# Cross-attention and feed-forward kernel: the first feed-forward product moves between the queries and the output projection, and two others move up

## The chip, the cores and the metric

The kernel runs on one core of a Trainium2 chip. The metric is the device time of one execution in microseconds (us); less is better. The core's engines run side by side, each through its own list of instructions in a fixed order, and wait for one another on semaphores: TensorE (PE; its weight loads are shown apart as PEld), VectorE (DVE), ScalarE (ACT), GpSimd (POOL) and SyncE (SP), which issues most transfers.

## The reference

For x of shape (4, 2048, 512) and a context of shape (4, 128, 384) in float32 it computes one cross-attention layer and one feed-forward layer, each with a residual:

```
q = layernorm(x) @ w_q + b_q;  k = ctx @ w_k + b_k;  v = ctx @ w_v + b_v      # 16 heads of 32
weights = softmax(q k^T / sqrt(32));  out = weights @ v
x = x + out @ w_o + b_o
h = layernorm(x)
x = x + sqrt((h @ cos(theta + theta_noise))**2 + (h @ sin(phi + phi_noise))**2)
```

## The kernel before, in words

The 8192 rows of x are cut into 32 tiles of 256 rows (two halves of 128, called w = 0 and 1). Weights, keys and values are prepared once. Every float32 matrix is split into a high and a low part, and a product of such matrices is three matmuls for each of four slices of the inner dimension, so twelve (`product3`, L846).

The work is pipelined over tiles: in step s the loop handles the attention of tile s, the queries and score maxima of tile s+1 (`q_tile`), the first normalisation of tile s+2 (`t1`) and the feed-forward of tile s-1 (`ffn`). Each engine's list is written out by hand, step after step, so the order in the code is the order in which an engine works, and a `wait` holds up all that stands behind it on that engine. Steps run from -2 to 33. All four kinds of work are there in steps 1 to 29, and step 30 lacks only t1.

TensorE's list in a full step is: scores and values of tile s with the queries of tile s+1 between them; output projection 0 (rows of half 0) and 1; eight products for the score maxima (L947), which need the high part of the queries; four feed-forward products, numbered 0 to 3 (cosine and sine weights for half 0, then for half 1); the transposes of the row maxima (L1014); the transposes of t1's normalised tile (L964, wait for `xn1_ready`); the first scores of the next tile (L886); and the transposes of tile s's second normalised tile (L964 too, wait for `xn2_ready`).

Products land in the four banks of `gen`, which are shared: the queries use banks 0 and 1, the output projections 2 and 3, the transposed maxima 2, the transposes of t1 banks 0 and 1, those of tile s banks 0 and 3. `FFN_BANK` gives the banks of the four feed-forward products.

The other engines' lists in such a step are the same before and after the change. ScalarE: the high part of the queries (L570), the issue of the load of x (L534, which waits until the result of tile s-2, whose place x takes, is stored), square 0 of the feed-forward (L511), the negated maxima (L591), square 1, the masked keys for the next maxima (L602), square 2, the high part of t1's transposes (L522), exponentials, square 3, the high part of tile s's transposes. VectorE: the parts of the attention (the last is L731), the low part of the queries (L763), residual 0 (L695, x plus output projection 0), its statistics, two maxima (L702), residual 1, six maxima with the statistics of residual 1 between them, the statistics of the new x (L689), the normalisation of t1 (L672), the low part of t1's transposes (L718), the normalisation of tile s (L672 again). GpSimd: the addition of the feed-forward's result to x (L419), the inverse deviations (L412, L414), the addition of the bias row to t1 (L436).

Of the kernel before, what the change touches and what calls it, by code (L numbers as in the profile page):

```python
# [32 lines left out]
SUB = T // P  # L33
NT = NB * LQ // T
FT = D // P
# [17 lines left out]
CONSTS = 5  # L53
STACK_CONSTS = 2

Q_BANK, WO_BANK, FFN_BANK, MAXT_BANK, TR1_BANK, TR2_BANK = (0, 1), (2, 3), (0, 1, 3, 2), 2, (0, 1), (0, 3)
V_BANK = (2, 3, 2, 3)
EXP_LN_SET = "natural_log_exp_and_others"
ANGLE_TILES = 2 * FT
# [32 lines left out]
def wait(eng, sem, tile, per, n):  # L92

    if tile.c * per + n > 0:
        eng.wait_ge(sem, min(tile.c * per + n, NT * per))


def is_step(s, c):
    return s.c == c
# [19 lines left out]
def xattn_ffn(nc, x, ctx_768, w_q, b_q, w_k, b_k, w_v, b_v, w_o, b_o, theta, phi, theta_noise, phi_noise, out):  # L119
    with ExitStack() as stack:  # L120
# [6 lines left out]
        def sem(name):  # L127
            return stack.enter_context(nc.semaphore(name))
# [125 lines left out]
        x2_ready = sem("x2_ready")  # L254
        tr2_mm = sem("tr2_mm")
        xt2_hi = sem("xt2_hi")
        xt2_ready = sem("xt2_ready")
        ffn_mm = sem("ffn_mm")
        sq_done = sem("sq_done")
# [581 lines left out]
        def _(pe):  # L841
            def product3(out_, left, right, k_tiles=range(FT)):

                for f in k_tiles:
                    for n, (a, b) in enumerate(((0, 0), (0, 1), (1, 0))):
                        last = pe.matmul(out_, left(a, f), right(b, f), start=(f == 0 and n == 0),  # L846
                                         stop=(f == FT - 1 and n == 2))
                return last
# [27 lines left out]
            def step(s):  # L876
                q_tile, t1, ffn = s + 1, s + 2, s + -1
# [63 lines left out]
                def scores_for_max(some):  # L941

                    for i in some:
                        w, g = i // NG, i % NG
                        if i >= 4:
                            wait(pe, max_ready, q_tile, SUB * NG, i - 3)
                        pe.matmul(smax_bank(i), qt[:, 0, g, P * w:P * (w + 1)],  # L947
                                  kmask[:, g].rearrange("p j k -> p (j k)"), start=True, stop=True).then_inc(smax_mm, 1)

                def feed_forward(u, k_tiles=range(FT)):  # L950
                    w, weights = u // 2, wsin if u % 2 else wcos
                    if is_step(ffn, 0) and u < 2:
                        pe.wait_ge(trig_lo, FT * (u + 1))
                    last = product3(gen[:, FFN_BANK[u], :], lambda a, f: xt2[:, a, f, P * w:P * (w + 1)],
                                    lambda b, f: weights[:, b, f], k_tiles)
                    if FT - 1 in k_tiles:
                        last.then_inc(ffn_mm, 1)
# [9 lines left out]
                def output_projection(w):  # L967

                    product3(gen[:, WO_BANK[w], :], lambda a, f: att_t[:, a, f, P * w:P * (w + 1)],
                             lambda b, f: wo[:, b, f]).then_inc(wo_mm, 1)  # L970

                if ffn.exists and not q_tile.exists:
                    wait(pe, xt2_ready, ffn, 2, 2)
                    wait(pe, sq_done, s + -2, 2 * SUB, 2 * SUB)
                    feed_forward(0)
                    feed_forward(1)
                if s.exists:
                    if is_step(s, 0):  # L980
# [5 lines left out]
                if q_tile.exists:  # L986
# [3 lines left out]
                    wait(pe, exp_done, s, PAIRS, PAIRS)  # L990
                    scores_for_max(range(4))
                if s.exists:
                    output_projection(1)
                if is_step(s, FIRST + 1):
                    v_product(2)
# [1 line left out]
                    scores_for_max(range(4, 6))  # L997
                    wait(pe, q_ready, q_tile, 2, 2)
                if ffn.exists and q_tile.exists:
                    wait(pe, xt2_ready, ffn, 2, 2)  # L1000
                    feed_forward(0)
                if q_tile.exists:
                    scores_for_max(range(6, SUB * NG))
                if is_step(s, FIRST + 1):
                    v_product(3)
                    pe.wait_ge(v_ready, 3)
                if ffn.exists and q_tile.exists:
                    feed_forward(1, range(FT - 1))

                if q_tile.exists:  # L1010
                    wait(pe, max_ready, q_tile, SUB * NG, SUB * NG)
# [2 lines left out]
                        last = pe.transpose(gen[0:NH, MAXT_BANK, P * w:P * (w + 1)], rowmax[:, w], ident[:])  # L1014
                    last.then_inc(maxt_mm, 1)
                if ffn.exists and q_tile.exists:
                    feed_forward(1, range(FT - 1, FT))
                if ffn.exists:
                    wait(pe, x2_ready, s, SUB, SUB)
                    feed_forward(2)  # L1020
                if is_step(s, FIRST):
                    pe.wait_ge(ktlo_ready, 2)
# [11 lines left out]
                if s.exists:  # L1034
# [4 lines left out]
                    transposes(1, TR2_BANK, tr2_mm)  # L1039

            steps(step)


# [23 lines left out]
```

## Time and profile before

| what | value |
|---|---|
| time, median of 3 runs | 1160.04 us (1159.07 to 1160.74) |
| the profiled execution's own time | 1162.34 us, its span 1160.5 us |
| TensorE matmul, busy | 1096.6 us, 94% of the span |
| TensorE weight loads, busy | 859.3 us, 74% |
| VectorE, busy | 825.9 us, 71% |
| ScalarE, busy | 644.8 us, 56% |
| GpSimd, busy | 284.1 us, 24% |
| mean granted clock of TensorE | 0.98 of full speed |

The profile is that of one execution. Busy times of engines overlap, and matmuls are pipelined, so a busy TensorE is not one at its peak: where TensorE waits is better read from the weight loads, which follow each other closely in a full stretch. The share of the chain of work that ended last that lies on TensorE is 76%.

### The profile page before, as it was taken

What the parts mean: (1) busy time and instruction counts of PE and PEld (TensorE: products, weight loads), DVE (VectorE), ACT (ScalarE), POOL (GpSimd) and SP (SyncE); (2) the same over time, 40 slices, a digit from 0 to 9 for tenths busy, and PEclk for the clock granted to TensorE, in tenths of its full rate; (3) what the DMA queues carried; (4) which work ended last, traced back from release to release, by engine and by line L of the source; (5) the groups of instructions that cost most, each with busy time, mean ns of one, the idle gap of its engine ahead of it and who ended that gap; (6) DMA issues with size and microseconds to landing.
All of it is one profiled execution on the core that took longest, in us unless ns stands there. A gap on an engine that the chain in (4) does not pass through costs nothing.

```text
span 1160.5 us, 19757 instructions
## 1 busy us (share of the span) xinstructions
PE 1096.6 (94%) x7292; PEld 859.3 (74%) x7292; DVE 825.9 (71%) x1714; ACT 644.8 (56%) x1178; POOL 284.1 (24%) x304
## 2 busy tenths in 40 slices
PE   4767999999999999999999999999999999999997
PEld 2445877777777777777777777787777777777775
DVE  5796677777777776777777677677777777777653
ACT  3355455666555556655555666555566655555642
POOL 6483121222122112212211221222122212212211
PEclk8877999999999999999999999999999999999999
DMA  6932333222333331233333223333322233333210
GB/s 226 219 99 47 74 92 92 75 56 54 92 92 92 92 89 55 51 82 92 92 92 92 66 53 68 92 92 92 92 76 53 56 92 92 92 92 84 56 45 36
DMA packets 35550, 98.01 MB, mean 84 GB/s; under 512 B 9344, under 2 KB 10368, under 8 KB 35072
## 3 DMA queue, kind: packets, MB, share of 16 engines
q1 hardware_dynamic: 30992, 80.51, 26.5%
q10 hardware_dynamic: 4464, 16.25, 5.5%
q8 instruction: 58, 0.95, 0.4%
q14 instruction: 36, 0.29, 0.1%
HBM read 25.96 MB, written 16.78 MB: 37 GB/s over the span
## 4 chain that ended last, share of the span: by engine, by line
PE 76%; DVE 15%; ACT 3%; DMA 2%; issue 2%; POOL 1%; SPq 0%; POOLq 0%; ACTq 0%
PE gen L846 51%; PE values_sums L896 9%; PE scores L886 6%; DVE att_t L731 6%; PE gen L964 5%; PE scores L947 2%; PE values_sums L947 2%; DVE att L740 2%; DVE att_t L727 2%; DVE rden L744 2%; ACT rden L503 1%; DMA xres<-in_x_dram 1%; DVE att L748 1%; ACT rden L498 1%; DMA kstack<-att_t 1%
## 5 line engine op out<-in xcount | busy, mean ns | idle before, releaser
L511 ACT ACTIVATE squares<-gen 128x512 f32<-128x512 f32 x128 | 76.5, 598 | 343.1 <-PE gen L846 339.7
L846 PE MATMUL gen<-wo,att_t 128*128 128x512 f32 x768 | 193.9, 401 | 16.8 <-DVE att_t L731 16.8
L846 PEld LDWEIGHTS gen<-xt,wq 128*128 128x128 f32 x1536 | 186.0, 188 | 26.3 <-issue 26.3
L846 PE MATMUL gen<-xt,wq 128*128 128x256 f32 x1536 | 199.1, 285 | 0.0
L846 PE MATMUL gen<-wsin,xt 128*128 128x512 f32 x768 | 196.4, 399 | 0.0
L846 PE MATMUL gen<-wcos,xt 128*128 128x512 f32 x768 | 189.9, 396 | 2.5 <-DVE xt L718 1.7
L846 PEld LDWEIGHTS gen<-wo,att_t 128*128 128x128 f32 x768 | 142.6, 189 | 55.0 <-DVE att_t L731 20.7
L419 POOL TENSOR_TENSOR xres<-xres,squares 128x512 f32<-128x512 f32 x62 | 83.8, 1373 | 388.5 <-ACT squares L559 388.5
L846 PEld LDWEIGHTS gen<-wcos,xt 128*128 128x128 f32 x768 | 144.0, 188 | 38.2 <-DVE xt L718 2.0
L846 PEld LDWEIGHTS gen<-wsin,xt 128*128 128x128 f32 x768 | 140.0, 188 | 30.1
L493 ACT ACTIVATE probs<-scores 128x512 f32<-128x512 f32 x256 | 139.0, 599 | 18.4 <-PE scores L886 17.9
L412 POOL TENSOR_TENSOR vareps<-meanvar,eps 128x2 f32<-128x2 f32 x64 | 21.2, 331 | 443.2 <-DVE meanvar L683 443.2
L718 DVE TENSOR_TENSOR xt<-gen,xt 128x512 fp32r<-128x512 f32 x128 | 85.0, 685 | 52.3 <-ACT xt L522 52.0
L740 DVE TENSOR_TENSOR att<-values_sums,rden 128x256 f32<-128x256 f32 x128 | 54.1, 422 | 79.8 <-ACT rden L503 42.5
L886 PE MATMUL scores<-qstack,kstack 97*128 97x256 f32 x512 | 92.7, 304 | 2.9 <-DMA qstack<-negmax 2.6
L695 DVE TENSOR_TENSOR xres<-gen,xres 128x512 f32<-128x512 f32 x64 | 44.2, 691 | 71.9 <-PE gen L846 71.9
L672 DVE TENSOR_SCALAR xn<-xres,meanvar,rstd 128x512 f32<-128x512 f32 x128 | 69.8, 586 | 34.3 <-POOL rstd L414 34.3
L731 DVE TENSOR_TENSOR att_t<-att,att_t 128x256 fp32r<-128x256 f32 x128 | 86.5, 676 | 1.1
L886 PEld LDWEIGHTS scores<-qstack,kstack 97*128 97x128 f32 x512 | 71.3, 195 | 18.1 <-ACT probs L493 13.4
L896 PE MATMUL values_sums<-probs,v_sb 128*32 128x256 f32 x1024 | 83.0, 396 | 1.8 <-DVE att L748 1.8
L602 ACT ACTIVATE kmask<-kstack 32x512 fp32r<-32x512 f32 x128 | 80.2, 627 | 6.6 <-DMA kstack<-att_t 5.5
L702 DVE TENSOR_REDUCE rowmax<-values_sums 128x4 f32<-128x512 f32 x128 | 82.0, 683 | 0.0
(107 smaller groups left out, 1476.8 us busy)
## 6 DMA issues: line engine op xcount, KB each, us to landing
qstack<-qt SPq DMA_DIRECT2D x384, 128.0 KB, 5.0
xres<-in_x_dram ACTq DMA_DIRECT2D x31, 512.0 KB, 6.2
out_dram<-xres SPq DMA_DIRECT2D x31, 512.0 KB, 2.9
kstack<-att_t SPq DMA_DIRECT2D x8, 256.0 KB, 9.0
probs<-in_L_xattn_w_q_dram SPq DMA_DIRECT2D x1, 1024.0 KB, 7.2
probs<-in_L_xattn_w_o_dram SPq DMA_DIRECT2D x1, 1024.0 KB, 5.5
kstack<-xt SPq DMA_DIRECT2D x4, 256.0 KB, 10.1
probs<-in_ctx_dram SPq DMA_DIRECT2D x1, 768.0 KB, 4.6
```

Source lines behind the costliest of these rows:

```text
L419: pool.tensor_tensor(xres[:, done.batch, w], xres[:, done.batch, w], sq_real[:, w], ALU.add).then_inc(result_ready, 1)
L493: act.activation(probs[:, k % 4], scores[:, k % 2], ACT.Exp, scale=SCALE).then_inc(exp_done, 1)
L511: act.activation(sq_imag if u % 2 else sq_real[:, u // 2], gen[:, FFN_BANK[u], :], ACT.Square).then_inc(sq_done, 1)
L602: last = act.activation(kmask[HD * j:HD * (j + 1), :, j, :], kstack[0:HD, j, :, t1.batch, :].bitcast(F32), ACT.Copy)
L672: last = dve.tensor_scalar(xn[:, part, w], xres[:, tile.batch, w], meanvar[:, r, 0:1], rstd[:, r:r + 1], ALU.subtract, ALU.mult)
L702: dve.tensor_reduce(rowmax[:, w].rearrange("p (j g) -> p g j", g=NG)[:, g], smax_bank(i).rearrange("p (j k) -> p j k", j=HG), AX.X, ALU.ma ...
L718: dve.tensor_tensor(xt[:, 1, 2 * k:2 * k + 2].rearrange("p f t -> p (f t)"), gen[:, banks[k], :], xt[:, 0, 2 * k:2 * k + 2].rearrange("p f ...
L731: dve.tensor_tensor(att_t[:, 1, g], att[:, g % 2], att_t[:, 0, g].bitcast(F32), ALU.subtract).then_inc(att_ready, 1)
L740: dve.tensor_tensor(a, values_sums[:, g % 2, 1], r, ALU.mult).then_inc(newton_a, 1)
L846: last = pe.matmul(out_, left(a, f), right(b, f), start=(f == 0 and n == 0), stop=(f == FT - 1 and n == 2))
L886: last = pe.matmul(scores[:, k % 2, i], kstack[0:KROWS, j0 + i, g, tile.batch], qstack[0:KROWS, j0 + i, g], start=True, stop=True)
L896: last = pe.matmul(values_sums[HD * j:HD * (j + 1), g % 2, part], ones[:] if part else v_sb[:, s.batch, HD * h:HD * (h + 1)], probs[:, (2 ...
```

## The change

Feed-forward product 0 moves on TensorE from between the maxima products to a place between the queries and output projection 0. Its bank changes from 0 to 3, which output projection 1 uses as well, so that one now waits until the square has read product 0. Product 1 takes the place that product 0 had, and product 2 takes that of product 1, with the transposes of the maxima before its last three matmuls. Product 3 stays. In the last two steps, which have no queries, the order of the products stays and only the bank changes.

```diff
-Q_BANK, WO_BANK, FFN_BANK, MAXT_BANK, TR1_BANK, TR2_BANK = (0, 1), (2, 3), (0, 1, 3, 2), 2, (0, 1), (0, 3)
+Q_BANK, WO_BANK, FFN_BANK, MAXT_BANK, TR1_BANK, TR2_BANK = (0, 1), (2, 3), (3, 1, 3, 2), 2, (0, 1), (0, 3)
...
-                if ffn.exists and not q_tile.exists:
+                if ffn.exists:
                     wait(pe, xt2_ready, ffn, 2, 2)
                     wait(pe, sq_done, s + -2, 2 * SUB, 2 * SUB)
+                    wait(pe, x2_ready, s + -1, SUB, SUB)
                     feed_forward(0)
+                if ffn.exists and not q_tile.exists:
                     feed_forward(1)
...
                 if s.exists:
+                    wait(pe, sq_done, ffn, 2 * SUB, 1)
                     output_projection(1)
...
                 if ffn.exists and q_tile.exists:
-                    wait(pe, xt2_ready, ffn, 2, 2)
-                    feed_forward(0)
+                    feed_forward(1)
                 if q_tile.exists:
                     scores_for_max(range(6, SUB * NG))
...
                 if ffn.exists and q_tile.exists:
-                    feed_forward(1, range(FT - 1))
+                    wait(pe, x2_ready, s, SUB, SUB)
+                    feed_forward(2, range(FT - 1))
...
                 if ffn.exists and q_tile.exists:
-                    feed_forward(1, range(FT - 1, FT))
-                if ffn.exists:
+                    feed_forward(2, range(FT - 1, FT))
+                if ffn.exists and not q_tile.exists:
                     wait(pe, x2_ready, s, SUB, SUB)
+                    wait(pe, sq_done, ffn, 2 * SUB, 1)
                     feed_forward(2)
```

TensorE's list before, in a full step from the end of the queries (`xt,wq`) to the first transposes of a normalised tile. Products with `wo` are the output projections, with `wcos` feed-forward 0 and 2, with `wsin` 1 and 3; `kmask` marks the maxima products and `rowmax` the transposes of the maxima.

```order
L846 MATMUL gen<-xt,wq 128x256 x36
L846 MATMUL gen<-wo,att_t 128x512 x12
L947 MATMUL scores<-kmask,qt 128x512 x2
L947 MATMUL values_sums<-kmask,qt 128x512 x2
L846 MATMUL gen<-wo,att_t 128x512 x12
L947 MATMUL scores<-kmask,qt 128x512 x2
L846 MATMUL gen<-wcos,xt 128x512 x12
L947 MATMUL values_sums<-kmask,qt 128x512 x2
L846 MATMUL gen<-wsin,xt 128x512 x9
L1014 MATMUL gen<-ident,rowmax 16x128 x2
L846 MATMUL gen<-wsin,xt 128x512 x3
L846 MATMUL gen<-wcos,xt 128x512 x12
```

One product, that with `wcos`, stands between the maxima products of output projection 1 and the last two maxima, and the transposes of the maxima come after two output projections, one whole product and nine matmuls of another.

The same stretch of TensorE's list now (the changed file's lines are three further down at the transposes of the maxima):

```order
L846 MATMUL gen<-xt,wq 128x256 x36
L846 MATMUL gen<-wcos,xt 128x512 x12
L846 MATMUL gen<-wo,att_t 128x512 x12
L947 MATMUL scores<-kmask,qt 128x512 x2
L947 MATMUL values_sums<-kmask,qt 128x512 x2
L846 MATMUL gen<-wo,att_t 128x512 x12
L947 MATMUL scores<-kmask,qt 128x512 x2
L846 MATMUL gen<-wsin,xt 128x512 x12
L947 MATMUL values_sums<-kmask,qt 128x512 x2
L846 MATMUL gen<-wcos,xt 128x512 x9
L1017 MATMUL gen<-ident,rowmax 16x128 x2
L846 MATMUL gen<-wcos,xt 128x512 x3
```

The product with `wcos` now follows the queries, and the transposes of the maxima come after two output projections, two whole products and nine matmuls of a third; behind them only three matmuls are left where fifteen were.

ScalarE's list, the same before and now, from the load of x on, with the semaphores that each instruction waits for. Output projection 1 now waits for the first of the two rows `squares<-gen`:

```order
L534 DMA xres<-in_x_dram 128x1024 [waits out_stored2]
L511 ACTIVATE squares<-gen 128x512 [waits result_ready,ffn_mm]
L591 ACTIVATE negmax<-gen 16x256 [waits negmax_loaded,maxt_mm]
L511 ACTIVATE squares<-gen 128x512 [waits sum_ready,ffn_mm]
L602 ACTIVATE kmask<-kstack 32x4x128 [waits smax_mm]
L602 ACTIVATE kmask<-kstack 32x4x128 x3
L511 ACTIVATE squares<-gen 128x512 [waits ffn_mm]
L522 ACTIVATE xt<-gen 128x512 [waits tr1_mm,q_mm]
```

Nothing moved here: the square that frees bank 3 stands behind a load that waits for a store, and everything from the negated maxima to the high part of t1's transposes stands behind the transposes of the maxima.

## Rows read from the trace of the kernel before

**Rows 1.** Granted clock of TensorE in 40 equal slices of the span, in tenths.

```profile
PEclk8877999999999999999999999999999999999999
```

**Rows 2.** Waits: engine, line <- releaser: total us, times, longest us.

```profile
PEld gen L846 <- DVE att_t L731: 20.7, 29, 0.8
...
PEld gen L964 <- DVE xn L672: 7.3, 5, 2.6
```

**Rows 3.** Timeline, weight loads: start us, us, what, count [idle before <- releaser].

```profile
289.03 2.63 PEld L846 LDWEIGHTS gen<-wo,att_t 128*128 128x128 f32 x12 [0.71 <-DVE att_t L731]
...
292.63 2.75 PEld L846 LDWEIGHTS gen<-wo,att_t 128*128 128x128 f32 x12
...
295.90 2.75 PEld L846 LDWEIGHTS gen<-wcos,xt 128*128 128x128 f32 x12
...
298.69 0.42 PEld L947 LDWEIGHTS values_sums<-kmask,qt 128*128 128x128 f32 x2
...
322.64 2.40 PEld L846 LDWEIGHTS gen<-wo,att_t 128*128 128x128 f32 x11 [0.71 <-DVE att_t L731]
```

**Rows 4.** Timeline, same step: VectorE up to t1's transposes.

```profile
295.86 0.69 DVE L695 TENSOR_TENSOR xres<-gen,xres 128x512 f32<-128x512 f32 x1 [1.05 <-PE gen L846]
...
300.65 1.28 DVE L689 BATCH_NORM_STATS2 stats<-xres 128x6 f32<-128x512 f32 x2
...
303.36 1.00 DVE L672 TENSOR_SCALAR xn<-xres,meanvar,rstd 128x512 f32<-128x512 f32 x2 [1.16 <-POOL rstd L414]
...
304.99 1.03 PEld L964 LDWEIGHTS gen<-ident,xn 128*128 128x128 f32 x8
```

**Rows 5.** Timeline, same step: ScalarE, and VectorE's low part.

```profile
293.03 0.33 ACTq L534 DMA_DIRECT2D xres<-in_x_dram  x1
...
302.62 0.60 ACT L511 ACTIVATE squares<-gen 128x512 f32<-128x512 f32 x1 [0.34 <-PE gen L846]
...
306.17 1.08 ACT L522 ACTIVATE xt<-gen 128x512 fp32r<-128x512 f32 x2
...
306.80 1.29 DVE L718 TENSOR_TENSOR xt<-gen,xt 128x512 fp32r<-128x512 f32 x2 [1.70 <-ACT xt L522]
```

**Rows 6.** Timeline, GpSimd's additions and the second normalisation, in two steps.

```profile
305.88 2.54 POOL L436 TENSOR_TENSOR xres<-xres,bo_row 128x512 f32<-128x512 f32 x2
...
306.46 2.65 PEld L846 LDWEIGHTS gen<-wsin,xt 128*128 128x128 f32 x12
...
308.00 1.16 DVE L672 TENSOR_SCALAR xn<-xres,meanvar,rstd 128x512 f32<-128x512 f32 x2
309.22 0.96 PEld L964 LDWEIGHTS gen<-ident,xn 128*128 128x128 f32 x8
...
507.70 2.54 POOL L436 TENSOR_TENSOR xres<-xres,bo_row 128x512 f32<-128x512 f32 x2
...
509.53 1.46 DVE L672 TENSOR_SCALAR xn<-xres,meanvar,rstd 128x512 f32<-128x512 f32 x2
...
511.04 1.09 PE L964 MATMUL gen<-ident,xn 128*128 128x128 f32 x8
...
524.36 2.63 PEld L846 LDWEIGHTS gen<-wo,att_t 128*128 128x128 f32 x12 [0.71 <-DVE att_t L731]
```

**Rows 7.** Last step with queries: the maxima's transfer is issued, the next scores start.

```profile
1109.02 0.52 SPq L356 DMA_DIRECT2D qstack<-negmax  x1
...
1111.69 0.65 PEld L886 LDWEIGHTS scores<-qstack,kstack 97*128 97x128 f32 x4
```

**Rows 8.** That transfer in all steps: time from its issue to its landing.

```profile
DMA to landing us min/median/max: 2.1/2.1/5.1
```

**Rows 9.** Stretches: busy us of PE, PEld, DVE, ACT, POOL (counts), clock, DMA share, GB/s.

```profile
95.00:100.00 5.00, 1.56 (x4) 0.47 (x4) 5.00 (x9) 1.57 (x3) 0.00 (x0) 0.75 0.00 0
1140.00:1145.00 5.00, 3.26 (x19) 2.58 (x18) 1.89 (x3) 2.52 (x4) 1.16 (x1) 1.00 0.00 0
```

**Rows 10.** Timeline, transposes of a normalised tile soon after the first of these stretches.

```profile
101.91 1.97 PE L964 MATMUL gen<-ident,xn 128*128 128x128 f32 x8 [2.12 <-DVE xn L672]
```

## The prediction

> **What bounds the kernel now.** I read the granted clock first: it is at its upper level from the fifth of forty slices to the last whole one [rows 1], so nearly all of the run is one repeated step. The list of waits then says where TensorE still stands idle in it: 29 times before the output projection, because VectorE has not finished the last low part of the attention (L731), and five times before transposes, because a normalised tile (L672) is late [rows 2]. The other waits of that list belong to engines that wait for TensorE. So I took one step in order of time, the one whose first output projection loads weights at 289.03 us. The next such load comes at 322.64: a step takes 33.61 us [rows 3]. In it the weight loads run one behind the other except for 0.71 us before 289.03. TensorE bounds the step, but the reader should look at how closely two results of VectorE run behind it. I call the transposes of tile s+2 (they wait for `xn1_ready`) A, and those of tile s (`xn2_ready`) B. A's tile is ready at 303.36 + 1.00 = 304.36 and A starts at 304.99, so it has 0.63 us to spare [rows 4]. B's tile is ready at 308.00 + 1.16 = 309.16, the product ahead of B has loaded its last weights at 306.46 + 2.65 = 309.11, and B starts at 309.22 [rows 6]. There nothing is to spare.
>
> **The change, part by part.** No instruction is added or removed, on TensorE or elsewhere; what moves is one product of twelve matmuls, and waits on it.
>
> *The filled wait.* The first feed-forward product needs nothing that is made late in the step: its input was completed before the last of the queries, and its new bank, the third, was last read by a residual of the step before. So it starts where the queries end and the 0.71 us of idle time goes, 29 times [rows 2, 3].
>
> *The pushed work.* The same product takes 2.79 us (295.90 to 298.69 [rows 3]). Behind it now stand output projection 0, four maxima products, output projection 1 and all of the maxima products. Up to the end of the maxima the order holds one more product than before: products two and three follow into the places of one and two. So everything from output projection 0 to the transposes of the maxima comes 2.79 - 0.71 = 2.08 us later, measured from the end of the queries. Only A and what follows it would come earlier on TensorE, by 0.71, if nothing held it.
>
> *The new waits.* Output projection 1 uses the bank that the first square on ScalarE has to read first. ScalarE reaches that square after it has issued the load of x at 293.03, which itself waits for a store; 0.33 for the issue and 0.60 for a square give 293.96 [rows 5]. Output projection 1 would load weights at 292.63 + 2.08 = 294.71 [rows 3], so 0.75 us is left and I cost the wait at nothing. If that cover were gone, every further microsecond would delay the maxima, the residual and all that follows. The waits for the residuals of this step come a product after them and cost nothing. Store and loads of x stay where they are on their queues; the transfer of the maxima is issued 2.08 later with its data.
>
> *Where it lands, first on VectorE.* VectorE works in a fixed order. It waits for output projection 1 (1.05 us before 295.86), then runs without a wait through residual, maxima and the statistics of the next x at 300.65 to A's tile at 304.36 [rows 4]. All of it moves by 2.08, since its only idle time is spent waiting for the very products that moved. A's tile is ready at 306.44 and A starts at 306.50 (0.06 after, as B now does [rows 6]), while TensorE is there at 304.99 - 0.71 = 304.28. **A new wait of 2.2 us stands there in place of the 0.71.** A starts 1.51 later than before.
>
> *Then on ScalarE.* It runs from the negated maxima to the high part of A's transposes without a gap but one, the 0.34 us for which it waits for the second product [rows 5]. That product is now long done, so the chain moves by 2.08 - 0.34 = 1.74: the high part starts at 307.91 instead of 306.17. VectorE takes the low part, now at 306.80, at 308.54, and B's normalisation, now at 308.00, at 309.74 [rows 5, 6].
>
> *Then against GpSimd.* The additions of the bias row (L436) run at 305.88 to 308.42, and B's normalisation ends 0.74 after them; in the step where they end at 510.24 it starts when 0.71 us of them is left, and ends at 510.99, which is 0.75 after them [rows 6]. Its start does not set its end; the end of GpSimd's work does. That work follows A's tile, so it moves by the whole 2.08 and ends at 310.50. B's tile is then ready at 310.50 + 0.74 = 311.24 and B starts at 311.30, again 2.08 later than now. TensorE would be there at 306.50 + 4.12 = 310.62 (4.12 is from A's start at 304.99 to 309.11 [rows 4, 6]), so it waits 0.7 us. Without the block the tile would be ready at 309.74 + 1.00, B at 310.80, 1.58 later than now. I take 2.08, since both kinds of step end on GpSimd, and keep 1.58 for the range.
>
> The Trainium skill, SBUF — State Buffer, section "Who interferes with whom", says that VectorE and GpSimd share a pair of ports as an exclusive lock, and that the one that comes second stands still for the other's whole instruction. By that rule the shift at B is 2.08, and by overlap without a lock it would be 1.58; the two ends 0.74 and 0.75 after GpSimd's agree with the lock.
>
> *The rest of the step* hangs on B: from B to the next output projection it is 322.64 - 309.22 = 13.42 us, and 524.36 - 511.04 = 13.32 in a step in which B started late [rows 3, 6]. I give 0.10 back.
>
> **The sum.** 28 steps have the wait now filled and also an A: 28 x (2.08 - 0.10) = 55.4. The first step with a feed-forward product has no such wait (29 waits, 30 steps), so it loses 2.79 - 0.10 = 2.7. The last of the 30 has no A; there the scores start at 1111.69, and the transfer of the maxima, issued at 1109.02, lands 2.1 later. With 2.08 more that is 1113.20, a loss of 1.5 [rows 7, 8]. In the two steps after it the order is as before and only a bank changes, with a whole product (2.79) to cover a square of 0.60: nothing. Together 55.4 + 2.7 + 1.5 = 59.6 us. On the profiled execution's own 1162.3 that is 1221.9; it stood 2.3 above the median of the runs shown, so from 1160.0 I expect **1219.6 us**, 5% slower.
>
> Bounds: without GpSimd's block 28 x 1.48 + 4.2 = 45.6, so 1206; I go down to 1202 for another 0.1 given back per step (2.8). At the other end the 0.71 is not won, because something else holds the first product at the end of the queries: 28 x 2.69 + 2.7 + 1.5 = 79.5, so 1240. I see no such thing in the rows and stay by 2.08.
>
> **The rivals.**
> - *The shift is absorbed (faster).* If VectorE's results had 2.08 us or more to spare at A and B, only the filled wait would count: 29 x 0.71 = 20.6, so 1139. For it speaks that VectorE and ScalarE both have idle time in the step; against it, that this idle time is waiting for the moved products, and that the spare is 0.63 at A and nothing at B [rows 4, 6]. It decides at 0.63 us of shift. Chance 3%, and 2% for a shift that dies out so that no change can be measured.
> - *The first square comes too late.* If the store lands 2 us later than now, output projection 1 waits 2 - 0.75 = 1.25 us more a step: 28 x 1.25 = 35, so 1255. Against it speaks that nothing ahead of the store moves. 4%.
> - *The clock falls.* From 95 to 100 us TensorE was busy for 1.56 of 5 us and the mean clock was 0.75, and soon after eight transposes took 1.97 us, against 1.09 at the upper level (2.4 GHz; the lower is 1.2) [rows 6, 9, 10]. If the 2.2 us wait brought the lower level each time, A alone would take 0.88 more: 28 x 0.88 = 25, so 1244 at least. Against it: late in the run TensorE was busy for 3.26 of 5 us and the clock stayed at 1.00 [rows 9]. 4%. The Trainium skill, TensorE: Matmul & The Clock Gate, part 1, says that the clock follows how busy TensorE has lately been; by that rule a wait put into a full stretch could cost more than itself, and the rows of the stretch at 1140 us show one that did not.
>
> **How the numbers follow.** The chain through A and B has 87%, and 1202 to 1240 are its ends. The rivals that this leaves out have 13% on both sides together, so it is the range. What a measurement of this kernel can tell from no change is about 0.2%, 2.3 us. Faster 3%, no change 2%, slower 95%.
>
> **What the next profile would show.** If I am right: no wait of TensorE before the output projection any more, and instead some 29 waits for the normalised tile of about 2 us before A and up to 0.7 before B; a step of 35.6 us; the first square directly behind the load of x, with output projection 1 not waiting; ScalarE's long wait no longer before the first square but before the negated maxima; the clock at its upper level. Wrong would be: a wait before output projection 1 (the second rival), transposes of about 2 us for eight (the third), A starting earlier than 1.5 us after its present place (the first), or B's tile ready well before 0.74 us behind GpSimd's additions (the lower bound).

## The result and the profile after

The changed kernel takes 1234.24 us (median of 4 runs, 1232.28 to 1236.09) against 1159.55 us before (1158.56 to 1160.74): a ratio of 1.0643, 95% interval 1.0622 to 1.0665. It is 74.7 us slower where 59.6 were forecast, and its time lies inside the range. The two profiled executions differ by 71.0 us in their spans (1231.5 and 1160.5).

The waits after, in the same view as [rows 2] (engine, line <- releaser: total us, times, longest us):

```profile
ACT negmax L591 <- PE gen L1017: 306.0, 31, 12.0
...
ACT squares L511 <- DMA out_dram<-xres: 98.4, 28, 5.4
PEld gen L964 <- DVE xn L672: 86.5, 48, 2.6
...
PEld gen L846 <- ACT squares L511: 5.4, 4, 1.6
```

The wait for the attention, 20.7 us in [rows 2], is gone. In its place the transposes wait for a normalised tile, 86.5 us where it was 7.3. ScalarE's long wait now stands before the negated maxima, and the first square waits for a store. The last line was not forecast: four times output projection 1 waits for that square.

One step after, in order of time, from the moved product (`wcos` at 368.86) to the next step's; it answers to [rows 3 to 6]. A is at 387.05 and B at 391.84:

```profile
368.86 2.63 PEld L846 LDWEIGHTS gen<-wcos,xt 128*128 128x128 f32 x12
...
370.77 0.34 SPq L332 DMA_DIRECT2D out_dram<-xres  x1
...
371.53 2.76 PEld L846 LDWEIGHTS gen<-wo,att_t 128*128 128x128 f32 x12
...
373.64 0.33 ACTq L534 DMA_DIRECT2D xres<-in_x_dram  x1
374.08 0.60 ACT L511 ACTIVATE squares<-gen 128x512 f32<-128x512 f32 x1 [3.26 <-DMA out_dram<-xres]
...
375.26 2.75 PEld L846 LDWEIGHTS gen<-wo,att_t 128*128 128x128 f32 x12
...
385.99 1.00 DVE L672 TENSOR_SCALAR xn<-xres,meanvar,rstd 128x512 f32<-128x512 f32 x2 [1.15 <-POOL rstd L414]
...
387.05 0.86 PEld L964 LDWEIGHTS gen<-ident,xn 128*128 128x128 f32 x8 [2.27 <-DVE xn L672]
...
388.35 1.08 ACT L522 ACTIVATE xt<-gen 128x512 fp32r<-128x512 f32 x2
388.51 2.54 POOL L436 TENSOR_TENSOR xres<-xres,bo_row 128x512 f32<-128x512 f32 x2
...
390.18 1.61 DVE L672 TENSOR_SCALAR xn<-xres,meanvar,rstd 128x512 f32<-128x512 f32 x2
...
391.84 0.86 PEld L964 LDWEIGHTS gen<-ident,xn 128*128 128x128 f32 x8 [0.85 <-DVE xn L672]
...
404.33 1.72 PEld L846 LDWEIGHTS gen<-wcos,xt 128*128 128x128 f32 x8
```

The reader sees the forecast chain: no idle time before the product, 2.27 us before A, 0.85 before B, and the second normalisation, 1.61 us long, ends at 391.79, which is 0.74 after GpSimd's additions (391.05). The step takes 35.47 us.

Not every step does. Between the transposes of the maxima of successive steps, 13 of 29 distances are 35.50 to 35.53 us and 12 are 36.40 to 36.45. The other four, 36.47, 36.66, 36.98 and 37.57, hold the waits for the square. Two stretches of equal length around A, first in a short step, then in a long one (busy us of PE, PEld, DVE, ACT, POOL, then granted clock):

```profile
386.00:392.00 6.00, 4.54 (x25) 3.64 (x26) 4.54 (x9) 4.90 (x9) 3.67 (x4) 1.00 0.01 3
566.00:572.00 6.00, 5.52 (x23) 4.84 (x24) 3.94 (x8) 3.81 (x7) 3.65 (x4) 0.72 0.00 0
```

And the long step's timeline from A on, TensorE's matmuls and the loads of B:

```profile
566.48 1.47 PE L964 MATMUL gen<-ident,xn 128*128 128x128 f32 x8 [1.84 <-DVE xn L672]
...
568.61 3.80 PE L846 MATMUL gen<-wsin,xt 128*128 128x512 f32 x12
...
572.02 1.02 PEld L964 LDWEIGHTS gen<-ident,xn 128*128 128x128 f32 x8
```

The mean clock is 0.72 in this stretch: it fell to its lower level after the wait at A. The last product before B takes 3.80 us instead of 2.97, and B no longer waits for its tile; TensorE itself is late. The wait at A is the same in all 29 steps, 1.84 or 1.85 us on the matmuls. In 13 of them the lower clock sets in 0.3 to 1.5 us after A's start.

The late square, in another step: store, load of x, square and output projection 1:

```profile
513.74 0.34 SPq L332 DMA_DIRECT2D out_dram<-xres  x1
...
518.21 0.34 ACTq L534 DMA_DIRECT2D xres<-in_x_dram  x1
...
518.65 0.60 ACT L511 ACTIVATE squares<-gen 128x512 f32<-128x512 f32 x1 [4.86 <-DMA out_dram<-xres]
...
519.30 2.63 PEld L846 LDWEIGHTS gen<-wo,att_t 128*128 128x128 f32 x12 [1.11 <-ACT squares L511]
```

The load was issued 4.47 us after the store, where 373.64 - 370.77 = 2.87 is usual, and output projection 1 stood 1.11 us on the weight loads.

So the account of the 29 distances is 29 x (35.51 - 33.61) = 55.1 for the chain, 13 falls of the clock at 36.42 - 35.51 = 0.91, which is 11.8, and 4.7 for the late squares (0.96, 1.15, 1.15 and 1.47). That is 71.6 of the 71.7 by which they grew. Ahead of them the changed kernel's execution is 1.6 us shorter, behind them 0.9 us longer, which makes the 71.0 us of the spans.

### The profile page after: what moved, and what is told of

Its sections match the earlier page's. It is cut to its first block, busy times and chain, and to the rows that moved or that the text cites. A ratio compares the mean times of both kernels' runs of the same rounds, so it can differ in the third digit from the quotient of the medians.

```text
span 1231.5 us, 19760 instructions
## 1 busy us (share of the span) xinstructions
PE 1122.8 (91%) x7292; PEld 871.2 (71%) x7292; DVE 835.2 (68%) x1714; ACT 642.2 (52%) x1178; POOL 285.4 (23%) x304
## 4 chain that ended last, share of the span: by engine, by line
PE 68%; DVE 13%; ACT 7%; POOL 5%; DMA 3%; issue 3%; SPq 1%; ACTq 0%; POOLq 0%
PE gen L846 46%; PE values_sums L896 10%; PE scores L886 5%; PE gen L964 4%; DVE rowmax L702 4%; ACT kmask L602 3%; DVE xn L672 3%; DVE xt L718 2%; PE values_sums L947 2%; PE scores L947 2%; DMA out_dram<-xres 2%; ACT squares L511 1%; DVE stats L689 1%; POOL xres L419 1%; ACT xt L522 1%
## 5 line engine op out<-in xcount | busy, mean ns | idle before, releaser
L846 PE MATMUL gen<-wsin,xt 128*128 128x512 f32 x768 | 204.5, 418 | 0.0
L846 PE MATMUL gen<-wcos,xt 128*128 128x512 f32 x768 | 196.6, 399 | 2.5 <-DVE xt L718 1.7
L846 PE MATMUL gen<-wo,att_t 128*128 128x512 f32 x768 | 190.1, 396 | 3.7 <-ACT squares L511 3.6
L846 PEld LDWEIGHTS gen<-wsin,xt 128*128 128x128 f32 x768 | 154.4, 204 | 36.0
L591 ACT ACTIVATE negmax<-gen 16x256 fp32r<-16x256 f32 x32 | 11.9, 373 | 306.0 <-PE gen L1017 306.0
L846 PEld LDWEIGHTS gen<-wcos,xt 128*128 128x128 f32 x768 | 139.8, 188 | 33.7 <-DVE xt L718 2.0
L964 PE MATMUL gen<-ident,xn 128*128 128x128 f32 x512 | 75.3, 294 | 65.9 <-DVE xn L672 65.9
L964 PEld LDWEIGHTS gen<-ident,xn 128*128 128x128 f32 x512 | 60.6, 149 | 89.1 <-DVE xn L672 86.5
L672 DVE TENSOR_SCALAR xn<-xres,meanvar,rstd 128x512 f32<-128x512 f32 x128 | 81.5, 678 | 34.3 <-POOL rstd L414 34.3
L886 PE MATMUL scores<-qstack,kstack 97*128 97x256 f32 x512 | 97.3, 315 | 3.8 <-issue 2.1
```

The source lines that it names most:

```text
L672: last = dve.tensor_scalar(xn[:, part, w], xres[:, tile.batch, w], meanvar[:, r, 0:1], rstd[:, r:r + 1], ALU.subtract, ALU.mult)
L886: last = pe.matmul(scores[:, k % 2, i], kstack[0:KROWS, j0 + i, g, tile.batch], qstack[0:KROWS, j0 + i, g], start=True, stop=True)
L964: last = pe.transpose(gen[:, banks[k], at:at + P], xn[:, part, w, P * f:P * (f + 1)], ident[:])
```

## The experiments

The theory after the result: output projection 0 starts a product later, VectorE's tile for A and GpSimd's additions come later by as much, and two of the rivals add to it in some steps, the clock and the square. Each ratio is to runs of the kernel before that were measured beside it.

**The order without the shared bank.** Output projection 1 goes to bank 0, and the wait for the square moves behind it:

```diff
-Q_BANK, WO_BANK, FFN_BANK, MAXT_BANK, TR1_BANK, TR2_BANK = (0, 1), (2, 3), (3, 1, 3, 2), 2, (0, 1), (0, 3)
+Q_BANK, WO_BANK, FFN_BANK, MAXT_BANK, TR1_BANK, TR2_BANK = (0, 1), (2, 0), (3, 1, 3, 2), 2, (0, 1), (0, 3)
...
-                    wait(pe, sq_done, ffn, 2 * SUB, 1)
+                    wait(pe, q_ready, q_tile, 2, 2)
                     output_projection(1)
...
                     wait(pe, x2_ready, s, SUB, SUB)
+                    wait(pe, sq_done, ffn, 2 * SUB, 1)
                     feed_forward(2, range(FT - 1))
```

> The changed kernel, but output projection 1 uses bank 0 (it waits for the low part of the queries instead of the first square). Theory (VectorE's results come late because output projection 0 starts 2.08 us later): only the four waits for the first square go, 5.4 us of weight-load idle in all, so about 1229 to 1231 us, a ratio to before of about 1.060. Rival (sharing the third bank with output projection 1 is what costs): back to 1160 to 1175 us, a ratio under 1.015.

Measured: 1229.97 us, 1.0594 (1.0577 to 1.0612), some 5 us less than the full change. Its trace has no wait of an output projection for ScalarE, though three of its stores land late as well, and steps of 35.5 and 36.4 us alternate as before. Sharing the third bank costs 4.7 us in four steps and nothing in the others.

**The wait at A filled.** Nine matmuls that nobody reads stand before A:

```diff
+                    if ffn.exists:
+                        for i in range(9):
+                            pe.matmul(gen[:, 0, :], xt2[:, 0, i % FT, 0:P], wcos[:, 0, i % FT], start=(i == 0), stop=(i == 8))
                     wait(pe, xn1_ready, t1, 1, 1)
```

> The changed kernel with nine more matmuls, whose result nobody reads, on TensorE ahead of transposes A, where it now waits 2.28 us. Theory (in 14 steps the granted clock falls to its lower level after that wait, which adds 0.9 us each): the clock stays at 1.00, all steps take about 35.5 us, and 12 to 13 us are won back although work was added: about 1221 us, ratio 1.053. Rival (the longer steps of 36.4 us have another cause, a transfer for one): no gain, 1234 us, ratio 1.064 or more.

Measured: 1223.22 us, 1.0539 (1.0523 to 1.0555): 1.04% of the time before, 12 us, won by adding work. The stretch from 200 to 1200 us, and one step, the nine loads (L1030) and A:

```profile
200.00:1200.00 1000.00, 981.82 (x6532) 774.13 (x6531) 691.32 (x1448) 540.96 (x999) 201.67 (x222) 1.00 0.28 73
```

```profile
561.52 2.05 PEld L1030 LDWEIGHTS gen<-wcos,xt 128*128 128x128 f32 x9
563.75 0.90 PEld L964 LDWEIGHTS gen<-ident,xn 128*128 128x128 f32 x8 [0.17 <-DVE xn L672]
```

The same stretch of the changed kernel has a clock of 0.98; here it is 1.00, and no step of 36.4 us is left; 25 take 35.5 us, and four, with a late store, 36.7 to 37.0. That the longer steps come from the clock, and the clock from the idle time at A, is shown.

**GpSimd's additions moved.** The addition of the bias row to tile s+2 is made at the start of step s+1 instead of in step s:

```diff
+                if q_tile.exists:
+                    wait(pool, xn1_ready, q_tile, 1, 1)
+                    for w in range(SUB):
+                        last = pool.tensor_tensor(xres[:, q_tile.batch, w], xres[:, q_tile.batch, w], bo_row[:], ALU.add)
+                    last.then_inc(xb_ready, 1)
                 if new.exists:
                     inverse_deviation(new, 0, stats1_ready, vareps1_ready, rstd1_ready, xn1_ready)
...
-                    wait(pool, xn1_ready, new, 1, 1)
-                    for w in range(SUB):
-                        last = pool.tensor_tensor(xres[:, new.batch, w], xres[:, new.batch, w], bo_row[:], ALU.add)
-                    last.then_inc(xb_ready, 1)
```

> The changed kernel with GpSimd's addition of the bias row moved to the start of the next step, so that it no longer runs beside the normalisation of tile s. Theory (that normalisation stands still until GpSimd's instruction has ended): it takes 1.00 us instead of 1.62, transposes B start 0.6 us earlier, 28 x 0.6 = 17 us less: about 1217 us, ratio 1.050. Rival (they merely run side by side and ScalarE's high part sets the start of B): no change, 1234 us, ratio 1.064.

Measured: 1219.24 us, 1.0497 (1.0472 to 1.0521), 15 us less, or 17 by the ratios. Second normalisation and B in one step:

```profile
562.16 0.99 DVE L672 TENSOR_SCALAR xn<-xres,meanvar,rstd 128x512 f32<-128x512 f32 x2
563.21 0.86 PEld L964 LDWEIGHTS gen<-ident,xn 128*128 128x128 f32 x8 [0.23 <-DVE xn L672]
```

The normalisation takes 0.99 us instead of 1.61, and the short steps 34.91 us instead of 35.51. GpSimd's block is real and worth 0.6 us in a short step. In the steps in which the clock falls it is worth nothing: they take 36.4 us as before, since TensorE itself is late there. So the 29 distances are only 11.4 us shorter, and the rest of the gain lies ahead of them; that it came out near the 17 us expected, which counted 0.6 in every step, is in part chance.

**Only the first product moved.** The kernel before, with the whole first product ahead of output projection 0; the second and third stay where they were, the first uses bank 3 as in the full change, and output projection 1 uses bank 0 (`EARLY` is 4 here; it is 1 and 2 further down):

```diff
-                if ffn.exists and not q_tile.exists:
+                if ffn.exists:
                     wait(pe, xt2_ready, ffn, 2, 2)
                     wait(pe, sq_done, s + -2, 2 * SUB, 2 * SUB)
-                    feed_forward(0)
+                    wait(pe, x2_ready, s + -1, SUB, SUB)
+                    feed_forward(0, range(EARLY if q_tile.exists else FT))
+                if ffn.exists and not q_tile.exists:
...
-                if ffn.exists and q_tile.exists:
-                    wait(pe, xt2_ready, ffn, 2, 2)
-                    feed_forward(0)
+                if ffn.exists and q_tile.exists and EARLY < FT:
+                    feed_forward(0, range(EARLY, FT))
```

> The kernel before with the whole first feed-forward product moved between queries and output projection 0, but the second and third left in their old places (output projection 1 in bank 0, so no wait for the square). Theory (what costs is that output projection 0 starts 2.08 us later): nearly the loss of the full change, 1210 to 1232 us, ratio 1.045 to 1.062; TensorE now waits about 2 us before the transposes of the maxima instead of before A. Rival (what costs is that the second and third product moved ahead of the transposes of the maxima): 1150 to 1170 us, ratio about 1.00.

Measured: 1219.03 us, 1.0503 (1.0483 to 1.0523). Every step takes 35.50 to 35.55 us, the short step of the full change. TensorE now waits for the maxima too: in one step, before the last two maxima products (where the view names no releaser, only `issue`), their transposes, A and B; then the wait at the transposes in total, and the clock:

```profile
559.72 0.19 PEld L948 LDWEIGHTS values_sums<-kmask,qt 128*128 128x128 f32 x1 [1.41 <-issue]
560.26 0.19 PEld L948 LDWEIGHTS values_sums<-kmask,qt 128*128 128x128 f32 x1 [0.35 <-DVE rowmax L703]
...
563.24 0.10 PEld L1017 LDWEIGHTS gen<-ident,rowmax 128*16 128x16 f32 x2 [0.82 <-DVE rowmax L703]
...
566.87 0.91 PEld L965 LDWEIGHTS gen<-ident,xn 128*128 128x128 f32 x8 [0.17 <-DVE xn L673]
...
571.67 0.86 PEld L965 LDWEIGHTS gen<-ident,xn 128*128 128x128 f32 x8 [0.83 <-DVE xn L673]
```

```profile
PEld gen L1017 <- DVE rowmax L703: 27.2, 31, 2.8
```

```profile
200.00:1150.00 950.00, 901.24 (x6052) 693.31 (x6051) 673.92 (x1393) 524.93 (x965) 194.38 (x214) 1.00 0.30 75
```

The wait before the transposes of the maxima is 0.8 us, not the 2 us expected; more of it stands before the last two maxima products. So the late start of output projection 0 alone makes the step of 35.5 us. The moves of the second and third product add nothing to that step, but they gather TensorE's wait at A, where the clock then falls; with the wait in smaller pieces it does not. With the same banks in both, the run with these moves (own bank, above) is at 1.0594 and this one at 1.0503, some 10 us apart, near the 11.8 of the account.

**A part of the product moved: three or six of twelve matmuls.** The same edit with `EARLY` 1 and 2.

> The kernel before with only the first three of the product's twelve matmuls (0.70 us) between queries and output projection 0, the other nine in the old place; output projection 1 in bank 0. Theory (the loss is the delay of output projection 0, and B has nothing to spare): the wait of 0.71 us is filled and output projection 0 starts when it did; A starts up to 0.57 us earlier, B when it did, since VectorE sets it: 1155 to 1161 us, ratio 0.996 to 1.001. Rival (TensorE's order bounds the step, so each filled wait is won): 29 x 0.71 = 20 us less, 1139 us, ratio 0.982.

> As the run with three matmuls, but with six of twelve (1.40 us) between queries and output projection 0. Theory: output projection 0 starts 1.40 - 0.71 = 0.69 us later and B with it, 29 x 0.6 to 0.69 = 17 to 20 us more: 1175 to 1180 us, ratio 1.015 to 1.018. Rival (there is slack of a microsecond or so and the loss begins beyond it): 1160 us, ratio 1.00.

Measured: three matmuls 1157.74 us, 0.9976 (0.9961 to 0.9991); six 1177.80 us, 1.0138 (1.0122 to 1.0154). The steps take 33.51 and 34.14 us, against 33.61 with none and 35.53 with twelve. Six to twelve is 1.39 us more of step for six matmuls more, as long as they take: each one that does not fit the wait is paid in full. With three, here the fill, output projection 0, A and B of neighbouring steps:

```profile
301.28 0.91 PEld L965 LDWEIGHTS gen<-ident,xn 128*128 128x128 f32 x8 [0.17 <-DVE xn L673]
...
302.75 2.54 POOL L437 TENSOR_TENSOR xres<-xres,bo_row 128x512 f32<-128x512 f32 x2
...
304.17 1.86 DVE L673 TENSOR_SCALAR xn<-xres,meanvar,rstd 128x512 f32<-128x512 f32 x2
306.08 0.86 PEld L965 LDWEIGHTS gen<-ident,xn 128*128 128x128 f32 x8 [0.80 <-DVE xn L673]
...
318.61 0.53 PEld L847 LDWEIGHTS gen<-wcos,xt 128*128 128x128 f32 x3
...
319.40 2.63 PEld L847 LDWEIGHTS gen<-wo,att_t 128*128 128x128 f32 x12 [0.25 <-DVE att_t L732]
```

The wait before output projection 0 is down to 0.25 us, and 0.80 us of wait stands before B, where the normalisation again ends 0.74 after GpSimd (306.03 and 305.29). The idle time went from one place to another.

**The additions moved, in the kernel before, and both together.** The edit on GpSimd alone, then with three matmuls in the wait:

> The kernel before, with GpSimd's addition of the bias row moved to the start of the next step and nothing else. Theory: B's tile is then ready 0.16 to 0.46 us earlier, but TensorE itself comes to B only at 0.05 to 0.1 us before the present start: 1155 to 1160 us, ratio 0.996 to 1.00. Rival (GpSimd's block is what bounds the step before): 0.16 to 0.46 a step, 5 to 13 us less, 1147 to 1155 us, ratio 0.989 to 0.996.

> Both: three matmuls in the wait before output projection 0, and the addition of the bias row moved to the start of the next step. Theory (B has two limits that lie 0.1 us apart, TensorE's order and GpSimd's block, so only both together win): A about 0.57 us earlier, B about 0.6 us earlier, 29 x 0.6 = 17 us less: 1143 us, ratio 0.985. Rival (a third limit, ScalarE's chain or the exponentials, holds B): 1155 to 1160 us, ratio 0.996 to 1.00.

Measured: alone 1157.01 us, 0.9966 (0.9953 to 0.9978); both 1136.99 us, **0.9795** (0.9782 to 0.9808), faster than either kernel and 24 us below the one before. Alone, the steps are 33.57 us long, so of its 4 us only about 1 lies in the steps, and the rest before them in the two executions that were profiled. With both, a step takes 32.90 us:

```profile
494.16 0.86 PEld L965 LDWEIGHTS gen<-ident,xn 128*128 128x128 f32 x8 [0.54 <-DVE xn L673]
...
495.46 2.65 PEld L847 LDWEIGHTS gen<-wsin,xt 128*128 128x128 f32 x12
...
498.15 1.03 PEld L965 LDWEIGHTS gen<-ident,xn 128*128 128x128 f32 x8
```

B starts behind the product ahead of it (495.46 + 2.65 = 498.11) with no wait. Each edit alone wins next to nothing in a step and both win 0.71 us, because B had two limits that lay 0.05 us apart [rows 6]. The 29 distances are 18.8 us shorter, a little more than the 17 expected, and the rest of the 24 lies before them.

**All three remedies on the changed kernel.** Own bank, filled wait and later additions together, to see what remains.

> The changed kernel with all three edits at once: output projection 1 in bank 0, nine unread matmuls ahead of transposes A, the addition of the bias row at the start of the next step. Theory (square, clock and GpSimd's block each add to a loss of which VectorE's late tile for A is the rest): every step takes 34.9 us, the clock stays up, about 1197 to 1202 us, ratio 1.032 to 1.036; what is left is A's start, 1.5 us later than before. Rival (the three overlap, or a removed wait comes back in another place): 1206 us or more, ratio over 1.039.

Measured: 1199.03 us, 1.0333 (1.0314 to 1.0352), inside what was expected; nearly every step takes 34.91 or 34.92 us and the clock stays up. A and B in one step:

```profile
587.78 0.90 PEld L964 LDWEIGHTS gen<-ident,xn 128*128 128x128 f32 x8 [0.17 <-DVE xn L672]
...
591.96 0.87 PEld L964 LDWEIGHTS gen<-ident,xn 128*128 128x128 f32 x8 [0.21 <-DVE xn L672]
```

What remains, 1.3 us a step, is VectorE's late tile: A waits for it even behind nine matmuls more.

## Why the prediction was right, and where it was not

Times are counted from the start of the moved product, which was forecast at 289.03 - 0.71 = 288.32 in the step of [rows 3] and is 368.86 in the step shown above.

- *The filled wait* was right: no wait is left before that product or output projection 0. The bank was not last read by a residual, as I wrote, but by the copies of B's transposes, which are the product's own input. In the step shown they end at 399.27, 5.06 us before the next such product, so nothing came of it.
- *The pushed work and VectorE's chain* were right in size. A was forecast 306.50 - 288.32 = 18.18 us behind the product and came 18.19 behind it, after 2.27 us of wait (2.2 forecast).
- *ScalarE's chain* was forecast at 19.59 and came at 19.49; it does not set the end.
- *GpSimd's block* was right: B was forecast 22.98 us behind the product and came 22.98 behind it. The later-additions run shows the cause, since without them B's tile is ready 0.6 us earlier. The normalisation starts 0.42, 0.71, 0.87 or 1.12 us before the additions end, in the rows shown of three kernels, and ends 0.74 or 0.75 us after them each time. The Trainium skill's rule of an exclusive lock (SBUF — State Buffer, "Who interferes with whom") agrees with these rows.
- *The step*: 1.98 us more were forecast, 1.90 came. In the 29 distances that is 55.1 us against 29 x 1.98 = 57.4.
- *"I cost the wait at nothing"*, for the square that output projection 1 waits for, was wrong. The 0.75 us of cover holds in 25 steps and not in four, where the load waits 1.6 to 2.1 us longer for its store: 4.7 us.
- *The clock* is the larger miss. The rival was right in its mechanism and got 4%. I argued from one stretch at the end of the run in which the clock stayed up through a wait of like length, 1.74 us on the matmuls [rows 9]. One stretch can't show that, and the same wait lets the clock fall in 13 distances and not in the others. It cost 11.8 us, 0.91 in a step that it hit. That this lies near the rival's 0.88 is luck: 0.88 was to come from A alone, and A took 1.47 us instead of 1.09, while the product behind it lost 0.83 and the wait at B took part of the loss up.

The term that failed is thus that of the rivals. They were set beside the forecast as other outcomes, while they were additions to it, each in a part of the steps: 16.5 of the 71.6 us in the account. That the time still lies inside the range is luck: its upper end stood for the 0.71 us not being won, and they were won.

## What to carry to other kernels

Before an idle gap on the busiest engine is filled with work that it has to do anyway, compare the length of the fill with the gap: what goes beyond it delays all that stands behind, here by 2.08 us a step, of which 1.90 came out in the step's length; and what fits is won only if the next results have as much to spare. Where two limits lie close together, test them together, since each edit alone shows nothing. A wait of two microseconds in a full stretch of TensorE can cost a lower clock as well, in some steps and not in others; count that as an addition to the forecast, not as another outcome.

## What the runs showed of the hardware that was not expected

The granted clock fell to its lower level (1.2 GHz) after the wait of 1.84 us on the matmuls at A in 13 of 29 distances, and stayed at the upper one (2.4 GHz) in the other 16 with the same wait and the same order of work. Which steps are hit is not shown by these rows. The rule of the Trainium skill that the clock follows how busy TensorE has lately been (TensorE: Matmul & The Clock Gate, part 1) fits the run in which unread matmuls kept it up.

The store that the load of x waits for usually lets that load be issued 2.8 to 3.0 us after it. In 4 of 28 steps of the changed kernel it took 4.5 to 5.0 us, in none of the kernel before, and in 4 of 28 steps of the fastest kernel too (4.4 to 5.1 us). There no output projection waits for the square, but in two of the four the load of x lands so late that VectorE's statistics of it start late, and the next step takes 33.23 and 33.38 us instead of 32.90:

```profile
490.38 1.29 DVE L690 BATCH_NORM_STATS2 stats<-xres 128x6 f32<-128x512 f32 x2 [0.27 <-DMA xres<-in_x_dram]
```

Why these stores land late stays open; no run here was made for it.
